# Five early weights on their own semaphores and staging places, and a reordered hand-over from attention to the last stage

## What was changed

Early weights: their order becomes Wo, k, v, q, gate, each with a semaphore of its own. Wo, k and v are staged in buffers that are free once the 26th half unit is done (`w_low` at 22), q and gate once the 28th is (24); before, all five waited for the last one (25), and each split waited for all five. They are split at steps 59, 60, 62 and 63, not 63 to 66. The third expert's load is issued behind the last exchange of the row maxima, not ahead of it.

Tail: the transposes of the third tile of attention's output follow the last weighting at once, and Wo's second product follows them; before, that product stood ahead of the last two weightings. The highs of the last two experts' weights go from DVE to ACT, the last expert's split moves behind the third tile's residual, and the first operations of DVE are reordered.

```diff
-        STAGE_EARLY = [at(140 * K, KC * D), BEB[:, 0:KC * P], BEB[:, KC * P:KC * P + KC * HD], at(132 * K, KC * D),
-                       BEB[:, KC * P + KC * HD:KC * P + KC * HD + KC * NE]]
+        STAGE_EARLY = [at(132 * K, KC * D), at(160 * K, KC * P), at(162 * K, KC * HD), at(140 * K, KC * D),
+                       at(163 * K, KC * NE)]
...
-        pieces = [("q", I["w_q"], KC * D, QW), ("k", I["w_k"], KC * P, KW), ("v", I["w_v"], KC * HD, VW),
-                  ("wo", I["w_o"], KC * D, WOW), ("gate", I["w_gate"], KC * NE, GW),
+        pieces = [("wo", I["w_o"], KC * D, WOW), ("k", I["w_k"], KC * P, KW), ("v", I["w_v"], KC * HD, VW),
+                  ("q", I["w_q"], KC * D, QW), ("gate", I["w_gate"], KC * NE, GW),
...
-        early_piece_at = {63: [0], 64: [1, 2], 65: [3], 66: [4]}
+        early_piece_at = {59: [0], 60: [1, 2], 62: [3], 63: [4]}
...
-                return STAGE_EARLY[i], S("stage"), N_EARLY, None
+                return STAGE_EARLY[i], S(f"stage_{pieces[i][0]}"), 1, None
...
+            sp.wait_ge(S("w_low"), N_HU - 3 - 4)
+            for i in (0, 1, 2):
+                load_piece(i)
             ring_main.wait_full(sp, ("u", 9, HF - 1))
             load_piece(N_EARLY)
-            sp.wait_ge(S("w_low"), N_HU - 4)
-            for i in range(N_EARLY):
+            sp.wait_ge(S("w_low"), N_HU - 1 - 4)
+            for i in (3, 4):
                 load_piece(i)
...
                 for tt in range(2, TT):
-                    if tt == TT - 1:
-                        load_piece(NW + 2)
                     minus_max_rows(tt)
...
-            for i in range(NW + 3, NW + NE):
+            for i in range(NW + 2, NW + NE):
                 load_piece(i)
...
+            def expert_high(e):
+                slot, loaded, count, _ = stage(NW + e)
+                act.wait_ge(loaded, 16 * count)
+                high(EW[e][0], slot.rearrange("p (k d) -> p k d", k=KC), WSCALE, S("expert_high_act"))
...
             deviation("D", "x", 1, EPS)
+            expert_high(NE - 2)
...
+                if s == LEAD + 1:
+                    expert_high(NE - 1)
...
+                if i == N_EARLY:
+                    dve.wait_ge(S("piece"), N_EARLY)
...
-                V.tensor_scalar(EW[e][0], w, WSCALE, None, ALU.mult).then_inc(S("expert_high"), 1)
-                dve.wait_ge(S("expert_high"), e + 1)
+                if e >= NE - 2:
+                    dve.wait_ge(S("expert_high_act"), e - NE + 3)
+                else:
+                    V.tensor_scalar(EW[e][0], w, WSCALE, None, ALU.mult).then_inc(S("expert_high"), 1)
+                    dve.wait_ge(S("expert_high"), e + 1)
...
             c_residual(0)
-            c_moments(1)
             a_low(LEAD)
             d_in(0)
-            c_residual(1)
+            c_moments(1)
             divide(2 * TT - 1)
             t_low("D", 0, ring_tail, ("TD", 0))
+            c_residual(1)
             d_in(1)
             gate(0)
             split_expert(NE - 2)
-            split_expert(NE - 1)
...
                     d_in(t)
+                if s == LEAD + 1:
+                    split_expert(NE - 1)
...
-                if u == LEAD_AT + 4:
-                    out_product(1)
-                if u == NU + 1:
-                    a_transposes(LEAD)
                 if 1 <= u <= NU:
                     weigh(u - 1)
+                if u == NU:
+                    a_transposes(LEAD)
+                    out_product(1)
```

## The computation

```python
x = x + LN(lowbit_mlp(LN(x)))      # A: 4-bit weights with LoRA: q+k+v, o, then silu(g)*u, then down
x = x + LN(base_and_lora(LN(x)))   # B: W_base, sparsemax router over 8 LoRA experts
x = x + LN(attention(LN(x)))       # C: 32 heads of width 16, one shared k and v, ALiBi, causal, then Wo

def _L1_ffn_ref(x, W_gate, b_gate, W_e, b_e):                    # D: x = x + LN(this of LN(x))
    _, top_idx = jax.lax.top_k(x @ W_gate + b_gate, 2)
    y_all = jax.nn.relu(jnp.einsum('bsd,edh->bseh', x, W_e) + b_e)   # 8 experts, 512 x 512 each
    return jnp.take_along_axis(y_all, top_idx[..., None], axis=2).mean(axis=2)
```

## The kernel as it stood

| | |
|---|---|
| time, median of 3 runs | 820.67 us (818.62 to 821.53) |
| profiled execution, its own time | 820.43 us |
| its span in the trace | 818.6 us |
| PE busy | 736.6 us (90%), 4046 matmuls |
| DVE busy | 610.6 us (75%) |
| ACT busy | 415.8 us (51%) |
| chain that ended last, by engine | PE 70%, DVE 15%, ACT 8%, DMA 3%, issue 3% |
| largest line of that chain | PE L1342, 39% |

### One profiled run, no edit

One profiled execution on the slowest core, in us unless ns is written; L12 is line 12 of the kernel. 1 busy time (PEld: TensorE's weight loads), 2 busy tenths in 40 slices (PEclk: granted clock), 3 DMA queues, 4 the chain that ended last, 5 costly groups with the idle time before them and its releaser, 6 DMA issues.

```text
span 818.6 us, 10552 instructions
## 1 busy us (share of the span) xinstructions
PE 736.6 (90%) x4046; PEld 346.8 (42%) x4046; DVE 610.6 (75%) x1072; ACT 415.8 (51%) x572; POOL 5.6 (1%) x18
## 2 busy tenths in 40 slices
PE   0559999999999799999779899999898999999996
PEld 0324444444444355554545335333234444444442
DVE  7987989999973666654688677667958686666766
ACT  7998999999983411111101444545661332232322
POOL 0100000000000000000000000000000000000000
PEclk9979999999999899999869999999998999999998
DMA  9952212312514202008022902000440000000000
GB/s 331 256 145 73 80 65 77 104 52 72 142 44 159 102 2 28 1 17 140 4 27 58 206 2 104 2 2 1 155 155 1 1 14 14 1 13 14 14 14 26
DMA packets 22937, 55.59 MB, mean 68 GB/s; under 512 B 4312, under 2 KB 11800, under 8 KB 20616
## 3 DMA queue, kind: packets, MB, share of 16 engines
q1 hardware_dynamic: 22312, 51.89, 21.8%
q0 software_dynamic: 576, 3.03, 1.5%
HBM read 49.38 MB, written 5.54 MB: 67 GB/s over the span
## 4 chain that ended last, share of the span: by engine, by line
PE 70%; DVE 15%; ACT 8%; DMA 3%; issue 3%; SPq 1%; DVEq 0%; ACTq 0%
PE psum L1342 39%; PE psum L1551 7%; ACT arena L662 6%; PE psum L1510 4%; PE psum L1633 4%; DVE arena L1119 3%; DVE arena L910 3%; PE psum L1474 3%; PE psum L1593 3%; PE psum L1618 2%; ACT arena L648 2%; PE psum L1333 2%; PE psum L1511 1%; DVE arena L1183 1%; PE psum L1620 1%
## 5 line engine op out<-in xcount | busy, mean ns | idle before, releaser
L1342 PE MATMUL psum<-arena 128*128 128x512 f16 (+3 forms) x1984 | 385.7, 352 | 2.6 <-DVE arena L910 1.5
L1342 PEld LDWEIGHTS psum<-arena 128*128 128x128 f16 x1984 | 178.3, 98 | 204.7 <-issue 6.7
L662 ACT ACTIVATE arena<-arena 128x1024 f32<-128x1024 f32 x174 | 171.1, 1059 | 5.2 <-DVE arena L928 5.1
L1119 DVE TENSOR_REDUCE arena<-psum 128x1 f32<-128x512 f32 (+3 forms) x176 | 107.7, 638 | 41.6 <-PE psum L1511 40.0
L825 ACT ACTIVATE arena<-psum 128x1024 f32<-128x1024 f32 x80 | 80.5, 1023 | 73.4 <-PE psum L1620 36.9
L648 ACT ACTIVATE arena<-psum 128x512 f16<-128x512 f32 (+1 forms) x74 | 39.8, 568 | 138.0 <-PE psum L1333 63.1
L910 DVE SCALAR_TENSOR_TENSOR arena<-psum,arena 128x512 f16<-128x512 f32 (+1 forms) x74 | 45.9, 642 | 69.0 <-ACT arena L648 68.9
L1510 PE MATMUL psum<-arena 80*128 80x128 f16 (+3 forms) x256 | 72.2, 322 | 10.0 <-DVE arena L1119 7.9
L859 ACT ACTIVATE arena<-arena 128x512 f32<-128x512 f32 x64 | 45.4, 720 | 60.5 <-DVE arena L1266 60.4
L1551 PE MATMUL psum<-arena 128*128 128x512 f16 (+1 forms) x370 | 75.6, 356 | 0.0
L1333 PE MATMUL psum<-arena 128*128 128x128 f32 x160 | 26.0, 308 | 42.9 <-DVE arena L970 29.8
(11 more groups left out here) (103 smaller groups left out, 661.9 us busy)
## 6 DMA issues: line engine op xcount, KB each, us to landing
arena<-in_w_e SPq DMA_DIRECT2D x8, 1024.0 KB, 4.9
arena<-in_codes_gu SPq DMA_DIRECT2D x14, 512.0 KB, 4.2
arena<-in_codes_attn SPq DMA_DIRECT2D x8, 512.0 KB, 11.0
arena<-in_x SPq DMA_DIRECT2D x4, 1024.0 KB, 8.7
arena<-q_half SPq DMA_DIRECT2D x32, 128.0 KB, 4.7
arena<-in_codes_down SPq DMA_DIRECT2D x7, 512.0 KB, 5.0
arena<-in_scales_down SPq DMA_DIRECT2D x14, 256.0 KB
q_half<-arena SPq DMA_DIRECT2D x16, 128.0 KB, 1.9
```

The costliest lines, as they stand in the source:

```text
L662: nc.scalar.activation(WB[n % 8], WB[n % 8], ACT.Prelu, bias=bias, scale=scale, alpha=slope).then_inc(S("line"), 1)
L1119: V.tensor_reduce(MX[:, tt, h:h + g], ring.at(key)[:, 0:g * w].rearrange("p (g w) -> p g w", g=g), AX_X, ALU.max).then_inc(ring.free(key), 1)
L1342: ins = mm(dst, l, r, start=(i == 0), stop=(i == len(pairs) - 1))
```

## Timing with the edit

Run time went down by 1.5%.

| | before | after |
|---|---|---|
| time, median of 4 runs | 820.20 us (818.62 to 821.53) | 808.23 us (807.90 to 808.61) |
| ratio to before, 95% interval | | 0.9853 (0.9834 to 0.9871) |
| profiled execution: its time, its span | 820.43, 818.6 us | 807.90, 806.1 us |
| PE busy | 736.6 us (90%) | 732.6 us (91%) |
| chain that ended last | PE 70%, DVE 15% | PE 77%, DVE 10% |

The change took 12.0 us off.

The account below looks back on a forecast made before the run. The prediction took PE to bound all three places, busy but for its gaps. Its terms, 7 + 4.3 - 0.5 = 10.8 us off, say 10.5, gave 810.2 us, with a range of 807.0 to 814.5.

Parts of the forecast that it names:

- Early weights, forecast 7 us: End of the 4-bit stage: PE's 5.07 us gap closes and the ten matmuls behind run faster; 5.1 + 2.0 = 7 us off.
- The tail, forecast 4.3 us: Hand-over to the experts: nearly all of PE's 3.11 and 0.92 us gaps and slow transposes go; 3 + 0.4 + 0.9 us off.
- The third expert's load, forecast 0.5 us worse: Row maxima exchange: the 1.82 us gap closes, but the later load and DVE's split lose it again; 0.5 us worse.
- The way to slower, 824 us: DVE, waiting in fixed order for Wo and the late expert load, holds up PE's banks; 5.07 us gap stays; slower 0.04.

## Afterwards

### Why the prediction was right in direction and 2 us short

**The main cause.** The kernel is 12.0 us faster because three gaps of PE (TensorE), in which it waited for DVE (VectorE), closed: 5.07 us at the end of the 4-bit stage, 3.11 and 0.92 us at the hand-over from attention to the experts. Behind the first two PE also ran at half its clock for some microseconds (granted clock 0.50), and that went with them: 2.0 and 2.4 us. Run alone, the early weights gave a ratio of 0.9909 (7.5 us) and the tail's part 0.9939 (5.5 us by medians); moving the third expert's load alone gave 1.0011, no difference.

**The sum.** The forecast was 810.2 us, 7 + 4.3 - 0.5 = 10.8 us off, rounded to 10.5; measured were 808.2 us and 12.0 off. Of the 2 us between the times 0.5 is the kernel before, whose median was taken at 820.67 us and came to 820.20. In the traces the terms are 7.25, 6.35 and 0, and 0.6 us were lost on the way, which no term held.

**Early weights, forecast 7 us: right.** It was said that the splits of Wo and k would fit under PE's matmuls, DVE would be through at 269 to 270 us, and PE would not wait. DVE was through at 270.1 us, PE's gap went from 5.07 us to nothing, the ten matmuls behind it from 3.87 to 2.32 us, and the traces are 7.25 us apart over that stretch. With the loads early but the splits at their old steps the kernel took 809.5 us and the gap was 1.08 us: the late loads made most of the gap, the steps the last microsecond. That kernel's median is 1.2 us over the changed one's, within the noise; its trace lost 1.3 us over that stretch.

**The tail, forecast 4.3 us: the step that was mis-sized.** The gaps were read right (3 and 0.9 us), but for the speed behind the first only its four transposes were counted, at 0.4 us. The 24 matmuls behind them (Wo's third product and the gate's first) ran mostly at half clock too: 5.12 us before, 3.04 after. The term was 2.4 us, 0.4 of the transposes and 2.0 of these matmuls, and the tail gave 6.35. A smaller miss cancelled out: the last weighting was to come 2.7 us earlier and came 2.1 earlier, as PE now waited 0.31 us for ACT ahead of it; DVE's new order made up 0.8 (from its copy of the last sums to the normed tile 3.7 us, before 4.5). What hid it is that a gate product with 8 columns is much shorter than one with 512 (in the changed kernel both together take 3.04 us), so that these 24 matmuls in 5.12 us look like two full products at full speed, which take 5.34 us. With the gap filled by 13 matmuls whose result nobody reads, and no data earlier, the same 24 took 3.10 us, so it was the idling that slowed them. (That kernel, with the first gap filled too, took 818.0 us against 820.3, half of what the two places cost; the half clock behind gaps further on lasted longer in its trace.) The granted clock over these matmuls and their transposes was 0.50 and then 0.61 on average before, 1.00 after. The Trainium skill, page "TensorE: Matmul & The Clock Gate", Part 1, says that an idle array falls to 1.2 GHz and a busy one gets 2.4; the granted clock of 0.50 behind the gap agrees.

**The third expert's load, forecast 0.5 us worse: nothing.** It was said that a gap would close and the time be lost again behind it. So it was: the gap of 1.82 us on the exchange of the row maxima closed, one of 2.19 us opened one step later, as DVE waited for the load and split it ahead of the sums. That cost 0.37 us, and a later wait of 0.36 us for sums went, so the changed kernel's lead was the same 6.1 us on both sides of the stretch.

**The way to slower, 824 us: did not happen.** It was that DVE, waiting in its fixed order for Wo, would hold up PE's banks. DVE did take Wo's low at step 59 ahead of the unpacking, but it had waited 3.10 us for PE just before, and PE ran on without a gap up to 276 us.

**What stayed small and open.** 0.6 us of the first gain was lost up to the last exchange: 0.4 behind a gap of 4.94 us and 0.2 behind the next one, of 4.24 us (three matmuls at 1.40 us, before 1.17). The change touches neither gap; in both places the half clock behind it lasted longer. What sets its length was not tried. Nor were the parts of the tail run one by one, but for the experts' splits: with both back on DVE ahead of the third tile's residual, a gap of 2.45 us opened, 1.7 us of half clock stood behind it, and the kernel took 811.0 us.

### What to carry to other kernels

Price a gap of TensorE with the rows behind it as well as with its own length: compare each with the same instructions elsewhere, form by form (a group mixes wide and narrow ones), and read the granted clock of that stretch. A load that only waits for a buffer should start when its own buffer is free, not when the last of a group is, and have its own semaphore; then the engine that must process it can do so in the time in which it waits anyway. When a transfer is moved out of the way of a small urgent one, look for who waits for the moved one: here the wait changed its place and kept its size.

### What the runs showed of the hardware

The half clock behind one and the same gap is not of one length. Behind the gap of 4.94 us at the end of block B, in stretches of 2 us from the first transposes on, the windows of PE say for the kernel before, the changed one and the one before with its two other gaps filled (columns: stretch, us, PE busy and its matmuls, granted clock as a share of 2.4 GHz, DMA share, GB/s):

```profile
400.20:402.20 2.00, 2.00 (x11) 0.50 0.00 0
402.20:404.20 2.00, 2.00 (x21) 0.50 0.00 0
404.20:406.20 2.00, 2.00 (x29) 0.97 0.00 0
```

```profile
393.50:395.50 2.00, 2.00 (x11) 0.50 0.00 0
395.50:397.50 2.00, 2.00 (x22) 0.50 0.00 0
397.50:399.50 2.00, 2.00 (x26) 0.76 0.00 0
```

```profile
401.60:403.60 2.00, 2.00 (x11) 0.50 0.00 0
403.60:405.60 2.00, 2.00 (x22) 0.50 0.00 0
405.60:407.60 2.00, 2.00 (x22) 0.53 0.00 0
```

The same work and the same gap, with PE busy throughout, and full speed comes back after 4.1, 5.0 and 5.9 us or so (an estimate from the third stretch of each). Against the kernel before, that moved the rest of the other two by 0.4 and 0.8 us, as much as a whole small change. A gap of 2.68 us (with the third expert's load moved alone) and one of 2.45 us (both splits on DVE) were each followed by the half clock about 1 us after PE had started again; one of 2.19 us in the changed kernel was not (granted clock 1.00 over the 2.9 us behind it). A copy of 8 KB behind a load of 1 MB in its queue landed after 4.5 us, and after 1.4 and 1.3 us in the two kernels without that load ahead of it, one copy in each trace.
